# A fused attention and column-FFN layer: the closing order of a head group rearranged, and one of the shift's three transfers issued from ScalarE

### Which function is being tuned?

```python
xn = _layernorm(x, axis=-1)
x = x + attention(xn) + ffn(xn)

# attention: 16 heads of 16, rotary, relative bias by bucket, causal
att = jnp.einsum('bhid,bhjd->bhij', q, k) + bias[None]
att = att * (1.0 / math.sqrt(D))
att = jnp.where(causal[None, None], att, -jnp.inf)
att = jax.nn.softmax(att, axis=-1)
y = jnp.einsum('bhij,bhjd->bhid', att, v)
return y.transpose(0, 2, 1, 3).reshape(B, T, C) @ Wp + bp

# ffn: 16 columns of 64 neurons, the best column alone is kept
logits = similarity + sigmoid(gelu(x @ gate_w1 + gate_b1) @ gate_w2 + gate_b2)
weights = mask_of_top_1 * softmax(logits)
cols = gelu(jnp.einsum('bsd,cdn->bscn', x, W_cols) + b_cols) * weights[..., None]
y = cols.reshape(Bq, Sq, -1) @ proj_w + proj_b + x
out = layernorm(y) * ln_g + ln_b
```

### Which lines change?

The order within `CLOSING` is new. "o_turn" moves from behind the last neurons to a place ahead of neurons (3, 0), the last piece but one, "shift_turn" to a place just ahead of the last piece, and "stats", "center" and "choose" go behind both of them, "finish" behind the last neurons. The third of the three transfers of `shift_t` is issued by ScalarE, which for this waits for its own copy. The place of "shift_turn" in ScalarE's list is now ahead of the last gelu.

```diff
 CLOSING = [("load", None), ("load_v", None), ("neurons", (0, 0)), ("neurons", (0, 1)), ("pv", NS - 1), ("o_out", 1),
            ("neurons", (1, 0)), ("neurons", (1, 1)), ("neurons", (2, 0)), ("shift", None),
-           ("stats", None), ("center", None), ("choose", None), ("neurons", (2, 1)), ("neurons", (3, 0)), ("finish", None),
-           ("neurons", (3, 1)), ("tie", None), ("o_turn", 1), ("shift_turn", None)]
+           ("neurons", (2, 1)), ("o_turn", 1), ("neurons", (3, 0)), ("shift_turn", None), ("stats", None), ("center", None),
+           ("choose", None), ("neurons", (3, 1)), ("finish", None), ("tie", None)]
@@ SyncE
                     elif stage == "shift_turn":
 
                         sp.wait_ge(bank_drained[i], use + 2)
-                        for r in range(3):
+                        for r in range(2):
                             sp.dma_start(stack_q[ag % 2][STACK + r:STACK + r + 1].rearrange("r h (q t) -> r (h q) t", t=P),
                                          shift_t[r * GH * NT:(r + 1) * GH * NT, :]).then_inc(shift_in, 16)
@@ ScalarE
                         act.activation(shift_t[:, :], bank[:, :].bitcast(BF16)[0:3 * GH * NT, 0:P], ACT.Copy) \
                             .then_inc(bank_drained[i], 1)
+                        act.wait_ge(bank_drained[i], use + 2)
+                        act.dma_start(stack_q[ag % 2][STACK + 2:STACK + 3].rearrange("r h (q t) -> r (h q) t", t=P),
+                                      shift_t[2 * GH * NT:3 * GH * NT, :]).then_inc(shift_in, 16)
```

### What does the profiler show before the change?

The page is one execution under the profiler, slowest core; times in us unless marked ns, Lnnn a source line. Parts: engine busy times, 40 slices in busy tenths (PEclk is TensorE's granted clock), DMA queues, the critical chain, the costliest instruction groups (busy, mean ns, idle before and its releaser), DMA issues.

```text
span 1926.4 us, 35089 instructions
## 1 busy us (share of the span) xinstructions
PE 1740.7 (90%) x10870; PEld 1054.7 (55%) x10870; DVE 1546.2 (80%) x5438; ACT 1109.1 (58%) x2150; POOL 783.1 (41%) x1020
## 2 busy tenths in 40 slices
PE   5679999999999999999999999999999999999887
PEld 3555555655556655556555555665555665555433
DVE  4678888878888887888887888887888888878883
ACT  3326665566665566665566665655666556655554
POOL 7652544243444344354434354434345434411110
PEclk8899999999999999999999999999999999999998
DMA  6683223333333423423333422332333332232201
GB/s 188 185 189 100 79 88 108 107 90 100 95 94 102 116 73 91 124 86 97 100 91 101 121 80 87 108 116 81 100 96 95 99 111 69 84 89 72 61 13 50
DMA packets 220470, 189.46 MB, mean 98 GB/s; under 512 B 63387, under 2 KB 195371, under 8 KB 220284
## 3 DMA queue, kind: packets, MB, share of 16 engines
q1 hardware_dynamic: 219840, 186.83, 33.7%
q10 hardware_dynamic: 444, 0.38, 0.1%
HBM read 118.64 MB, written 69.27 MB: 98 GB/s over the span
## 4 chain that ended last, share of the span: by engine, by line
PE 52%; DVE 30%; ACT 8%; issue 7%; DMA 1%; SPq 1%; POOL 1%; DVEq 0%; ACTq 0%; POOLq 0%
PE o_bank L1218 9%; PE rows L1239 9%; PE scores L1302 9%; PE scores L1201 7%; PE bank L1313 6%; DVE rows L1408 6%; DVE scores L1386 6%; DVE maxima L1413 6%; ACT probs L1075 4%; PE bank L1331 3%; PE bank L1263 3%; DVE maxima L1408 2%; PE bank L1257 2%; DVE scores L1388 1%; DVE y L1545 1%
## 5 line engine op out<-in xcount | busy, mean ns | idle before, releaser
L1075 ACT ACTIVATE probs<-scores 128x512 f32<-128x512 f32 (+1 forms) x1264 | 663.5, 555 | 518.2 <-DVE scores L1386 306.5
L1413 DVE TENSOR_REDUCE maxima<-rows 128x1 f32<-128x512 f32 (+4 forms) x896 | 478.9, 551 | 142.0 <-PE rows L1239 137.2
L1201 PE MATMUL scores<-stack_q,stack_k 99*128 99x512 bf16 (+1 forms) x1517 | 425.0, 331 | 72.5 <-ACT probs L1075 67.9
L1239 PE MATMUL rows<-stack_k,stack_q 96*128 96x256 bf16 (+3 forms) x2048 | 457.8, 289 | 16.1 <-DVE maxima L1408 6.9
L1408 DVE CUSTOM_DVE_ANT_0 rows<-rows,near_rows 128x256 f32<-128x256 f32 (+1 forms) x1024 | 392.8, 430 | 43.0 <-PE rows L1239 41.7
L1386 DVE TENSOR_TENSOR scores<-scores,near_cols 128x256 f32<-128x256 f32 x758 | 315.6, 429 | 61.8 <-PE scores L1201 61.7
L1239 PEld LDWEIGHTS rows<-stack_k,stack_q 96*128 96x128 bf16 x2048 | 181.1, 98 | 317.9 <-issue 113.2
L1218 PE MATMUL o_bank<-probs,v_aug 128*32 128x512 f32 (+3 forms) x3072 | 316.7, 500 | 3.3 <-ACT probs L1075 2.8
L1313 PE MATMUL bank<-w_proj,act_t 128*128 128x256 f32 x1024 | 257.1, 384 | 34.4 <-DVE y L1443 33.8
L1201 PEld LDWEIGHTS scores<-stack_q,stack_k 99*128 99x128 bf16 x1517 | 138.4, 97 | 237.6 <-ACT probs L1075 186.1
L1302 PE MATMUL scores<-again,w_cols 128*128 128x256 f32 x1024 | 262.7, 382 | 4.2 <-DMA b_cols<-in_b_cols_dram 4.2
(11 more groups left out here) (134 smaller groups left out, 2156.2 us busy)
## 6 DMA issues: line engine op xcount, KB each, us to landing
parts_d<-part SPq DMA_DIRECT2D x96, 256.0 KB, 2.2
stack_q<-parts_d SPq DMA_DIRECT2D x378, 64.0 KB, 2.9
stack_k<-parts_d SPq DMA_DIRECT2D x378, 64.0 KB, 2.2
kept_d<-kept SPq DMA_DIRECT2D x31, 512.0 KB, 2.9
again<-kept_d SPq DMA_DIRECT2D x31, 512.0 KB, 3.4
x<-in_x_dram SPq DMA_DIRECT2D x32, 256.0 KB, 3.4
turns<-turns_d SPq DMA_DIRECT2D x32, 256.0 KB, 2.9
v_d<-v SPq DMA_DIRECT2D x32, 256.0 KB, 2.4
```

The lines of the kernel that those rows point to most:

```text
L1075: act.activation(probs[:, (g * NS + s) % PROBS, h, 0:width], score_tile(b, g, arg, rings + ring_n[1])[:, 0:width], ACT.Exp, scale=float(D) ...
L1201: ins = pe.matmul(score_tile(b, g, arg, rings + ring_n[1])[:, c0:c0 + w], stack_k[g % 2][:, h, kb * P:(kb + 1) * P], stack_q[g % 2][:, h, ...
L1239: ins = pe.matmul(tile[:, c0:c0 + k1 - k0], stack_q[ag % 2][0:STACK, h, qb * P:(qb + 1) * P], stack_k[ag % 2][0:STACK, h, k0:k1], start=Tr ...
L1413: ins = dve.tensor_reduce(maxima[:, part, m:m + n], tile[:, c0:c0 + n * w].rearrange("p (n w) -> p n w", w=w), AX.X, ALU.max)
```

### How long did it take before?

| | before |
|---|---|
| median of 3 runs | 1928.33 us (1926.81 to 1931.84) |
| the profiled execution: its time, its span | 1928.21 us, 1926.4 us |
| TensorE matmul (PE) busy | 1740.7 us (90%) |
| VectorE (DVE) busy | 1546.2 us (80%) |
| ScalarE (ACT) busy | 1109.1 us (58%) |
| GpSimd (POOL) busy | 783.1 us (41%) |
| mean granted TensorE clock | 0.982 |
| chain that ended last | PE 52%, DVE 30%, ACT 8%, issue 7% |

### What did the forecast say?

The prediction took TensorE to bound the end of a group, idle until VectorE drains a bank. It summed 18 us for the hole plus 2 for transfers less 4 coming back, 16 us gained: 1912 us, between 1904 and 1923.

### Did it help?

New time over old: 0.9966, so close to no change.

| | before | after |
|---|---|---|
| median | 1929.19 us (1926.81 to 1932.53, 9 runs) | 1921.83 us (1921.06 to 1926.48, 9 runs) |
| ratio | | 0.9966, 95% interval 0.9958 to 0.9975 |
| span of the profiled execution | 1926.4 us | 1919.9 us |
| PE busy; DVE busy | 1740.7; 1546.2 us | 1744.8; 1549.6 us |

The change makes the kernel faster by 0.34%, or about 7 us. The forecast was a gain of 16 us.

The account below looks back on a forecast made before the run.

Parts of the forecast that it names:

- The wait that was named: End of a group: TensorE's columns wait for VectorE to drain the bank pair "o_turn" left; 33.8 us in all, to go.
- this term: Ends of a group: TensorE's hole about 0.5 us instead of 1.09 in the mean, 0.6 x 31 = 18 us gained.
- the sum had 0.05: Seam shown, last neurons' gelu to columns: gelu forecast to end near 936.65, columns to start near 936.7.
- the 4 us for what comes back: TensorE's new waits for VectorE or the shift's last piece: perhaps 4 us of the gain lost.
- a tenth of a microsecond early: Shift's last piece, which TensorE needs: said to have about a tenth of a microsecond to spare after the change.
- The transfers: SyncE's queue: transfers start over 1 us earlier and are fewer, most of 5.3 us of waits go; about 2 us gained.
- the first hardly touched: Waits for transfers, 5.3 us in seven cases: one is the first, which the change was said to hardly touch.
- the danger that was named: ScalarE's issue ahead of the last gelu: if it takes 1.46 us, it holds that gelu back by 0.9 us.
- the forecast's adverse case: ScalarE's issue takes 1.46 us and TensorE waits for the shift before the last neurons: about 1935 us; chance of slower 0.05.

### Why was the prediction half right?

**The wait that was named did go, and it is the cause of about half of what was won at the ends of the groups.** Before, TensorE stood idle 34.4 us at the ends of the groups, since VectorE drained late the bank that the columns' matmuls need. After the change that wait is gone; the gelu of the last neurons ends what is left, 19.7 us, 0.64 us at each end. 0.5 us was forecast, so 14.7 us instead of 18 us on this term. Part of the 0.14 us that is missing each time is that the columns start 0.14 us behind the gelu's end, where the sum had 0.05. But the columns start only 4.4 us earlier after VectorE begins the shift, summed over the 30 ends between the first and the last: 7.7 us earlier at 26 of them, 3.3 us later at four. The stretch behind that, from the columns to the first score, gives 4.2 us more, mostly because the transfers land earlier. Both come from the order: with the order alone the kernel took 0.9951 of the time before, with ScalarE's issue alone 0.9982, with both 0.9966. The measured 1921.83 us lies within the forecast's range (1904 to 1923), near its upper end, and the gain is 7 us where 16 were summed.

**The step that failed: the 4 us for what comes back, with the shift's last piece a tenth of a microsecond early.** The forecast named the wait of TensorE for that piece and put it in 4 us, together with all waits for VectorE. The piece arrives late. TensorE is ready to transpose the shift 1.08 us after VectorE begins it at 18 ends of a group and 1.46 us at 12 (this is when the last neurons start in the run that has the shift's transpose behind them), and can do so at 1.51 us: 18 x 0.43 + 12 x 0.05 = 8.3 us of new waiting. This is the main cause of the gain of 7 us where 16 were forecast. Of the 14.7 us 6.4 are left by it, and the columns start 4.4 us earlier; of the other 2 us, 0.3 are one end where the shift's transpose came 0.29 us later still, and 1.5 are 0.05 us at each of 30 ends, as from the start of the last neurons to the columns it now takes 2.21 us instead of 2.16, why was not tested. The trace of before had the late arrival to be read:

```profile
933.11 1.03 PE L1302 MATMUL scores<-again,w_cols 128*128 128x256 f32 x4
...
933.45 0.26 DVE L1421 TENSOR_REDUCE shift<-maxima 128x32 f32<-128x96 f32 x1
...
934.62 0.18 DVE L1434 CAST shift_p<-shift_l 128x32 bf16<-128x32 f32 x1
...
935.06 0.60 PE L1320 MATMUL bank<-ident,o_sb 128*128 128x128 f32 x4
```

The shift begins at 933.45 and ends at 934.80. In the new order the output's transposes and one piece of neurons run from 933.11. Counted by starts, 0.97 us for each piece of neurons and 0.43 us for the output's transposes, TensorE is ready near 934.5; counted by the modelled end of the neurons (934.25) and the transposes' full 0.60 us it is 934.85, about the tenth of the forecast. The first count is the one that came true: the last neurons can start at 1.08 us after the shift, which is 934.53 here. With one subtraction and two waits less in the shift's chain, the transpose came at 1.15 us, the columns 7.3 us earlier in all, and the kernel took 0.9931 of the time before instead of 0.9966. With the shift's transpose put back behind the last neurons, the columns started 16.4 us earlier than in the kernel before, near the 18 us of the sum, and the kernel took 0.9937 of its time.

**A mean hid the four ends that lose.** The forecast took 1.09 us at each of 31 ends (33.8 us, the part put down to VectorE), but by the timeline the idle time was 1.40 us at 13, 1.03 us at 12, 1.76 us at one, 0.52 us at the first and 0.37 us at the last four, where VectorE has the choice but no statistics to do ahead of the output. There the columns now start 0.75 us later after the shift (3.78 instead of 3.03), 1.05 at one of them, 3.3 us in all.

**The transfers: the size was low, and a row was misread.** From the columns to the first score 5.9 us are won over 30 ends, 1.7 of them by a higher clock at one end, so 4.2 us, with 2 us forecast. Of the 5.3 us of waits in seven cases the forecast called the first hardly touched; but the first, 0.5 us, went wholly, and it is the last, 3.5 us, that stays at 2.9. ScalarE's issue alone, in the old order, made the kernel 0.9982 of before. But together with the order it is nearly redundant: with the order alone and three issues by SyncE the ratio was 0.9951 (0.9935 to 0.9968), and the score moved, by 0.6 us, at the first and the last shift only. The order brings the shift's transpose 0.55 or 0.93 us forward and the first of the transfers 0.77 or 1.15 us, and that is enough. The Trainium skill, Trainium Kernel Development and Optimization, section Key Constraints, says that issuing DMAs from several engines saves the sequencer's issue time and nothing else; the trace agrees, as 0.62 us are won where the transfer is waited for, beside 0.59 us for one issue in SyncE's queue.

**ScalarE's issue, the danger that was named, does not hold the gelu back.** It takes 0.53 us (0.61 at most, not 1.46), starts 2.07 us after the shift and ends ahead of the last neurons. The gelu starts at 2.80 us with it and without it. The other half of the forecast's adverse case, that TensorE waits for the shift ahead of the last neurons, is what happened.

**What else comes back.** Between the first score and the next shift 27 groups take 1.6 us longer than before, 0.13 us in each of 12 groups, all of it 9.4 us behind the first score. The last four groups take 3.0 us longer, with the granted clock at its lower level for 17.1 us where before had 11.3; the end of the kernel is 2.7 us shorter, with a clock of 1.00 in its last part instead of 0.79, and its start 2.5 us longer. The end follows the clock in every profile and not the order; that the start and the last groups have nothing to do with the order is not shown. With the 1.7 us at one end these come to +1.2 us, so the cuts of the timeline that are the change's own give -7.7 us, beside 7.4 us between the medians.

### What carries over to other kernels?

When a stage is moved forward on the engine that is short of time, look at what the stage *reads*, with its own chain of small operations, before what it frees: here TensorE was rid of a wait of 1.40 us and got one of 0.43 us, as the six dependent VectorE operations of the shift took 1.36 us. Take the ready time by starts, not by the modelled ends of overlapping matmuls, and give each new wait between two engines a term of its own. A mean over all iterations is worth splitting by kind first, as those without the wait may lose. And before a late matmul is put down to a wait, compare the duration of those ahead of it: one end of a group looked as if a transfer had held it back by 1.7 us, and it was the clock.

### What did the runs show of the hardware?

A VectorE operation of 32 columns takes 0.18 to 0.19 us, and in a chain where each waits for the one before they start 0.22 us apart; the statistics of 256 columns take 0.41 us. The Trainium skill, VectorE: DVE Perf Modes, section "The TRN2 errata", tells of a fixed cost per instruction on SBUF sources, and the trace agrees as far as it goes, with eight times the columns at 2.2 times the duration, though in another operation.

Twelve matmuls of the columns (128 x 256, fp32) took 2.86 us with the granted clock at 1.00 and 4.54 us where it stood at 0.50 for most of them, behind an idle time of TensorE of 1.76 us in both cases.
